# Three edits to an eight-stage decoder kernel: one block, row-wise ends of two gated stages, and biases and transposes moved to TensorE in the last stage

## The diff under test

1. There is one block for all stages. GpSimd clears the semaphores of stages 1 to 3 during stage 4; the engines enter stage 5 by waits on semaphores of stage 4 (`expert_rows_made`, `expert_rows_taken`, `early_cleared`).
2. In both gated stages the last pair is worked on in two row tiles, each 2 x 128 wide, and each row tile has its own bank and its own `y_made`.
3. In the last stage the two input biases are no longer broadcast tiles that VectorE and GpSimd add. The bias divided by the weight's step is split in three bf16 parts on GpSimd in stage 5 and stored as rows; the inverse of each row's step is split in three as well, and one matmul over the 9 products adds `inv * bias` to the bank. ScalarE's SiLU then reads the bank itself, and VectorE multiplies by the value bank itself. The rounded float32 values, which still have the magic number added, are turned by TensorE as float32; ScalarE subtracts the magic number as it copies them out to bf16. The product of the last quarter goes from GpSimd to VectorE. The filler counts become 38 and 10 instead of 32 and 46 (two matmuls each).

```diff
@@ gated_phase: scalar (vector is alike)
-        for p in range(pairs):
+        for p in range(LAST):
...
+        for r in range(NT):
+            silu_of_last(r)
+        wait(act, down_made, 2 * (LAST - 1))
+        for r in range(NT):
+            act.wait_ge(row_hid, per * (r + 1))
+            nc.scalar.copy(of_row(hid_h[:, LAST % 2], r), of_row(hid[:, LAST % 2], r)).then_inc(row_high, 1)
@@ gated_phase: tensor
+        def last_downs():
+            pe.wait_ge(hid_l_ready, LAST)
+            for r in range(NT):
+                for j in range(2):
+                    down_row(LAST - 1, j, r)
+                pe.wait_ge(row_low, r + 1)
+                for j in range(2):
+                    ins = down_row(LAST, j, r)
+                ins.then_inc(y_made, 1)
...
-        products(pairs - 2)
-        products(pairs - 1, pairs - 3, pairs - 2, pairs - 1)
+        products(LAST - 1)
+        products(LAST, LAST - 2)
+        last_downs()
@@ channel_attention_phase: gpsimd
+        for n in range(PARTS):
+            split(nc.gpsimd.tensor_copy(g.bias_parts[:, n], g.bias_rest[:]))
+            if n < PARTS - 1:
+                split(nc.gpsimd.tensor_tensor(g.bias_rest[:], g.bias_rest[:], g.bias_parts[:, n], ALU.subtract))
@@ channel_attention_phase: tensor
+        pe.wait_ge(g.early_cleared, 1)
+        pe.wait_ge(g.expert_rows_taken, NT)
@@ bit_phase: vector
-                nc.vector.tensor_scalar(qx[:, r], rnd[:, r], MAGIC_ROUND, 127.0, ALU.subtract, ALU.min).then_inc(
-                    q_ready, 1)
...
-            nc.vector.scalar_tensor_tensor(pre[:, r, half(i)], ps_g[i][:], scale[:, r, 0:1], g.bias[0][:, half(i)],
-                                           ALU.mult, ALU.add).then_inc(pre_ready, 1)
...
+        def inverse_parts():
...
+            step.on(nc.vector.tensor_copy(inv_parts[:, :, 0], each(inv[:])))
...
+            dve.wait_ge(parts_made, 1)
+            nc.vector.tensor_copy(inv_rows[:], ps_i).then_inc(inv_rows_ready, 1)
...
+            nc.vector.tensor_tensor(hid[:, r, half(i)], act_g[:, r, half(i)], ps_v[i][:], ALU.mult).then_inc(hid_ready, 1)
...
-                nc.vector.tensor_scalar(qh[:, r, half(i)], hid[:, r, half(i)], MAGIC_ROUND, 127.0, ALU.subtract,
-                                        ALU.min).then_inc(h_ready, 1)
@@ bit_phase: scalar
-                nc.scalar.activation(val[:, r, half(i)], ps_v[i][:], ACT.Identity, scale=scale[:, r, 1:2]).then_inc(
-                    val_scaled, 1)
...
+                nc.scalar.activation(act_g[:, r, half(i)], ps_g[i][:], ACT.Silu, scale=scale[:, r, 0:1]).then_inc(
+                    silu_ready, 1)
...
-                nc.scalar.copy(qht[:, r, blocks], ps_t[i][:, blocks]).then_inc(ht_ready, 1)
+                nc.scalar.activation(qht[:, r, blocks(i)], ps_t[i][:], ACT.Identity, bias=g.minus_magic[:]).then_inc(
+                    ht_ready, 1)
@@ bit_phase: gpsimd
-                nc.gpsimd.tensor_tensor(val[:, r, half(i)], val[:, r, half(i)], g.bias[1][:, half(i)],
-                                        ALU.add).then_inc(val_ready, 1)
...
-        gate_times_value(nc.gpsimd, NT - 1, 1).then_inc(last_hid_ready, 1)
@@ bit_phase: tensor
-        keep_busy(nc, g, ps_g[0][:, 0:C], 32)
+        keep_busy(nc, g, ps_g[0][:, 0:C], 38)
...
+        def bias(bank, n, r, i):
+            return nc.tensor.matmul(bank[:], inv_rows[:, r], g.bias_rows[:, n, half(i)], start=False, stop=True)
...
-        keep_busy(nc, g, ps_y[:, 0:C], 46)
+        keep_busy(nc, g, bank_q[:].rearrange("p j t -> p (j t)"), 10)
...
-                ins = nc.tensor.transpose(ps_t[i][:, j], qh[:, r, j * P:(j + 1) * P], g.ident_bf[:])
+                ins = nc.tensor.transpose(ps_t[i][:, k], hid[:, r, j * P:(j + 1) * P], g.ident[:])
```

More of the change, by code:

```diff
@@ L1192, in gated_phase @@
     ps_u = [ph.ps(f"u{i}", [P, W2]) for i in range(2)]
-    ps_y = ph.ps("y", [P, NT, C])
+    banks_y = [ph.ps(f"y{r}", [P, BANK]) for r in range(NT)]
+    ps_y = [bank[:, 0:C] for bank in banks_y]
     if routed:
@@ L1310, in _ @@
                                     ALU.subtract).then_inc(hid_l_ready, 1)
-        dve.wait_ge(down_made, tiles)
-        ys = [ps_y[:, r] for r in range(NT)]
-        if not routed:
-            for r in range(NT):
[L1315 to L1318, removed]
+        wait(dve, hid_l_ready, LAST - 1)
@@ new lines, in _ @@
+        wait(dve, down_made, 2 * (LAST - 1))
+        for r in range(NT):
+            dve.wait_ge(row_high, r + 1)
+            nc.vector.tensor_tensor(of_row(hid_l[:, LAST % 2], r), of_row(hid[:, LAST % 2], r),
+                                    of_row(hid_h[:, LAST % 2], r), ALU.subtract).then_inc(row_low, 1)
+        for r in range(NT):
+            dve.wait_ge(y_made, r + 1)
+            ys = ps_y[r][:]
+            if not routed:
+                nc.vector.tensor_tensor(scaled[:, r], ys, g.down[:], ALU.mult).then_inc(scaled_ready, 1)
+                dve.wait_ge(scaled_ready, r + 1)
+                ys = scaled[:, r]
+            add_tile(nc, dve, g, r, ys, g.gates[:, gate:gate + 1], x_done, stats_done)
@@ L1359, in combining, with down_row @@
             ins.then_inc(c_made, 1)
+        def down_row(p, j, r):
+            t = 2 * p + j
+            at = slice(j * ROWS + r * P, j * ROWS + (r + 1) * P)
+            for m, (ht, wt) in enumerate(((hid_h, g.high), (hid_h, g.low), (hid_l, g.high))):
+                ins = nc.tensor.matmul(ps_y[r], ht[:, p % 2, at], wt[:, t % ring, 2 * C:3 * C],
+                                       start=(t == 0 and m == 0), stop=(t == tiles - 1 and m == 2),
+                                       skip_group_check=True)
+            return ins
         def down_product(p):
@@ L1363, in down_product @@
             for j in range(2):
-                t = 2 * p + j
                 for r in range(NT):
[L1366 to L1371, removed]
-                ins.then_inc(down_made, 1)
+                    ins = down_row(p, j, r)
+                ins.then_inc(down_made, 1)
+        def last_downs():
+            pe.wait_ge(hid_l_ready, LAST)
+            for r in range(NT):
+                for j in range(2):
+                    down_row(LAST - 1, j, r)
+                pe.wait_ge(row_low, r + 1)
+                for j in range(2):
+                    ins = down_row(LAST, j, r)
+                ins.then_inc(y_made, 1)
         def products(p, *downs):
@@ L2042 @@
 HB = HID // P
+PARTS = 3
 BIT_NAMES = ("bit_gate_w", "bit_val_w", "bit_out_w")
@@ L2193, in _ @@
         inputs()
[L2194 to L2198, removed]
+        inverse_parts()
         product(0, 0)
-        after(step.n)
         half_peak(0, 0)
@@ L2215, in _ @@
         half_peak(1, 0)
-        dve.wait_ge(last_hid_ready, 1)
+        product(1, 1)
+        after(step.n)
+        guarded(1)
         half_peak(1, 1)
-        after(step.n - 1)
-        guarded(1)
         after(step.n)
@@ L2282, in _ @@
             ins.then_inc(qt_made, 1)
-        for r in range(NT):
-            pe.wait_ge(qt_ready, r + 1)
-            for i in range(2):
-                for bank, w, made, read in ((ps_g[i], gate_w, gate_made, pre_ready),
-                                            (ps_v[i], val_w, val_made, val_scaled)):
-                    wait(pe, read, 2 * (r - 1) + i + 1)
-                    for h in range(CH):
-                        ins = nc.tensor.matmul(bank[:], qxt[:, r, h], w[:, h, half(i)], start=(h == 0),
-                                               stop=(h == CH - 1))
-                    ins.then_inc(made, 1)
@@ L2293, in _, with product, gate @@
-        keep_busy(nc, g, ps_y[:, 0:C], 46)
+        def product(bank, w, r, i):
+            pe.wait_ge(qt_ready, r + 1)
+            for h in range(CH):
+                nc.tensor.matmul(bank[:], qxt[:, r, h], w[:, h, half(i)], start=(h == 0), stop=False)
+        def bias(bank, n, r, i):
+            return nc.tensor.matmul(bank[:], inv_rows[:, r], g.bias_rows[:, n, half(i)], start=False, stop=True)
+        def gate(r, i):
+            wait(pe, silu_ready, 2 * (r - 1) + i + 1)
+            product(ps_g[i], gate_w, r, i)
@@ new lines, in value @@
+        def value(r, i):
+            wait(pe, hid_ready, 2 * (r - 1) + i + 1)
+            product(ps_v[i], val_w, r, i)
+        gate(0, 0)
+        value(0, 0)
+        pe.wait_ge(parts_ready, 1)
+        for r in range(NT):
+            ins = nc.tensor.transpose(ps_i[:, r], inv_parts[:, r].rearrange("p a b -> p (a b)"), g.ident_bf[:])
+        ins.then_inc(parts_made, 1)
+        gate(0, 1)
+        pe.wait_ge(g.bias_rows_loaded, 16 * 2 * NP)
+        pe.wait_ge(inv_rows_ready, 1)
+        bias(ps_g[0], 0, 0, 0).then_inc(gate_made, 1)
@@ L2295, in transposes @@
+        bias(ps_v[0], 1, 0, 0).then_inc(val_made, 1)
+        bias(ps_g[1], 0, 0, 1).then_inc(gate_made, 1)
+        value(0, 1)
+        bias(ps_v[1], 1, 0, 1).then_inc(val_made, 1)
+        for i in range(2):
+            gate(1, i)
+            bias(ps_g[i], 0, 1, i).then_inc(gate_made, 1)
```

(66 more changed lines are left out.)

222 lines of the change are left out of this document (115 added, 107 removed).

## The program it belongs to

```python
# 4: experts (32 of width 96 and a shared one of 192)
g = jnp.einsum('td,edf->tef', x, wg); u = jnp.einsum('td,edf->tef', x, wu)
act = jax.nn.silu(g) * u
routed = jnp.einsum('tef,efd,te->td', act, wd, combine)
# 6: SwiGLU, width 704
hdn = jax.nn.silu(xf @ gate_w.T * gate_s) * (xf @ up_w.T * up_s)
out = hdn @ down_w.T * down_s
# 8: BitNet, width 1024
def bit_linear(x, w, b):
    gamma_x = jnp.clip(jnp.max(jnp.abs(x), axis=-1, keepdims=True), 1e-05, None)
    scale_x = 127.0 / gamma_x
    x_dq = jnp.clip(jnp.round(x * scale_x), -128.0, 127.0) / scale_x
    gamma_w = jnp.clip(jnp.mean(jnp.abs(w)), 1e-05, None)
    w_dq = jnp.clip(jnp.round(w / gamma_w), -1.0, 1.0) * gamma_w
    return jnp.einsum('bsd,hd->bsh', x_dq, w_dq) + b
gate = jax.nn.silu(bit_linear(x, gate_w, gate_b))
val = bit_linear(x, val_w, val_b)
return bit_linear(gate * val, out_w, out_b)
```

## Baseline

| what | value |
| --- | --- |
| median of 2 runs | 256.53 us (255.57 to 257.48) |
| profiled execution | 255.35 us, slowest core's span 253.5 us |
| spans of the 8 cores | 250.5 to 253.5 us |
| granted TensorE clock, mean per core | 0.977 to 1.0 |
| TensorE busy (matmul) | 220.9 us, 87% |
| VectorE / ScalarE / GpSimd busy | 166.7 / 134.6 / 109.6 us |
| last quarter of the span, TensorE busy tenths | 9 9 9 8 7 9 6 9 5 4 |

### Profiler output for the unedited kernel

How to read it: one execution, slowest core, us unless ns; L and a number is a source line. 1 busy time by engine, 2 the same in 40 slices (tenths; PEclk the granted TensorE clock), 3 DMA queues, 4 the chain that set the end, 5 groups by cost and what they waited for, 6 DMA issues and landing times. The chain is left out here.

```text
span 253.5 us, 6360 instructions; the slowest of 8 cores (250.5 to 253.5 us)
## 1 busy us (share of the span) xinstructions
PE 220.9 (87%) x2576; PEld 189.0 (75%) x2577; DVE 166.7 (66%) x389; ACT 134.6 (53%) x279; POOL 109.6 (43%) x115
## 2 busy tenths in 40 slices
PE   0158989999999979999998999999999879996954
PEld 0134589887989979999988776666899778893732
DVE  0899487655735577545565989987655565755891
ACT  2676470397424476556534167777764177732611
POOL 1584301297710099888811069800100492022920
PEclk9999999999999999999999999999999999997985
DMA  6999999997340025640002970000000000000001
GB/s 202 288 321 324 334 309 324 339 274 236 121 127 1 3 58 191 200 175 3 0 0 51 339 216 6 3 3 3 0 3 0 0 3 4 4 3 0 3 0 41
DMA packets 9292, 28.56 MB, mean 113 GB/s; under 512 B 1390, under 2 KB 2542, under 8 KB 8240
## 3 DMA queue, kind: packets, MB, share of 16 engines
q1 hardware_dynamic: 9024, 27.33, 34.4%
q0 software_dynamic: 240, 0.83, 1.1%
HBM read 27.90 MB, written 0.26 MB: 111 GB/s over the span
## 5 line engine op out<-in xcount | busy, mean ns | idle before, releaser
L1268 POOL TENSOR_TENSOR experts_low<-ahead_moe_raw,experts_high 128x768 fp32r<-128x768 f32 x18 | 34.8, 1949 | 21.4 <-ACT experts_high L1236 21.4
L187 PE MATMUL wkv_ps_free<-all_ones_bf 128*128 128x128 bf16 x304 | 21.1, 234 | 12.1 <-POOL wkv_shift L471 12.1
L187 PEld LDWEIGHTS wkv_ps_free<-all_ones_bf 128*128 128x128 bf16 x304 | 19.5, 106 | 15.4 <-issue 14.0
L1554 DVE TENSOR_REDUCE ca_neg_max<-ca_ps_m 128x2 fp32r<-128x512 f32 x32 | 20.5, 686 | 2.5 <-PE ca_ps_m L1675 2.4
L1629 ACT ACTIVATE ca_prob<-ca_ps_s 128x512 f32<-128x512 f32 x32 | 16.9, 600 | 7.3 <-PE ca_ps_s L1696 6.8
L1309 DVE TENSOR_TENSOR moe_hid_l<-moe_hid,moe_hid_h 128x512 fp32r<-128x512 f32 x13 | 13.8, 1061 | 8.9 <-ACT moe_hid_h L1259 8.9
L893 POOL TENSOR_TENSOR experts_low<-ahead_moe_raw,experts_high 128x768 fp32r<-128x768 f32 x8 | 16.3, 2066 | 1.2 <-DVE ret_yn L850 1.0
L1275 DVE TENSOR_TENSOR moe_silu<-moe_silu,moe_ps_u 128x512 f32<-128x512 f32 x13 | 8.9, 688 | 11.2 <-ACT moe_silu L1242 11.2
L1369 PE MATMUL moe_ps_y<-experts_high,moe_hid_h 128*128 128x256 f32 x52 | 14.8, 285 | 0.6 <-DVE moe_hid_l L1309 0.6
L1348 PE MATMUL moe_ps_g<-experts_xh,experts_high 128*128 128x256 f32 x52 | 14.2, 294 | 1.4 <-POOL experts_low L1268 1.3
L1259 ACT CAST moe_hid_h<-moe_hid 128x512 fp32r<-128x512 f32 x13 | 8.1, 622 | 13.6 <-DVE moe_hid L1296 13.6
(11 more groups left out here) (380 smaller groups left out, 661.1 us busy)
## 6 DMA issues: line engine op xcount, KB each, us to landing
ahead_moe_raw<-in_moe_w SPq DMA_DIRECT2D x13, 768.0 KB, 5.1
swi_w_swi_raw<-in_swi_w SPq DMA_DIRECT2D x1, 2304.0 KB, 9.0
wkv_xs<-in_x_all SPq DMA_DIRECT2D x4, 512.0 KB, 7.4
all_v<-in_ctx SPq DMA_DIRECT2D x2, 1024.0 KB, 13.2
all_vt<-in_ctx_t SPq DMA_DIRECT2D x1, 2048.0 KB, 24.9
all_bit_wq<-in_ca_k SPq DMA_DIRECT2D x1, 1024.0 KB, 17.8
ahead_ret_pack<-in_ret_pack SPq DMA_DIRECT2D x1, 1024.0 KB, 20.9
all_bit_raw<-in_bit_gate_w SPq DMA_DIRECT2D x1, 1024.0 KB, 23.7
```

The source lines that it names most:

```text
L187: nc.tensor.matmul(bank[:, 0:P], g.ones_bf[:], g.ones_bf[:], start=True, stop=True)
L1268: nc.gpsimd.tensor_tensor(g.low[:, t % ring], g.moe_raw[:, t % RAW], g.high[:, t % ring], ALU.subtract).then_inc(low_ready, 1)
L1554: nc.vector.tensor_reduce(neg_max[:, u % 2, :, m, MAXROW:MAXROW + 1], ps_m[(NBLK * u + m) % 3][:], AX.X, ALU.max, negate=True).then_inc(ma ...
```

## Measured

Run time went down by 2.7%.

The changed kernel takes 248.65 us, median of 11 runs, against 255.78 us, median of 10, for the kernel before. The ratio is 0.9726 with a 95% interval of 0.9699 to 0.9753, about 7 us.

A forecast was written before the change was run, and what follows sets the result against it. The prediction took a serial chain, carried by VectorE in the last stage, to set the end. Savings of 4.4 us there, 1.0 expert end, 1.1 SwiGLU end and 0.5 boundary sum to 7.0, giving 249.5 us, range 246.8 to 252.5.

The forecast's parts named there:

- First gate to first product: Last stage, first gate matmul to first gate-value product: 5.15 us falls to about 2.3 without bias passes, 2.8 us saved.
- First product to last rounding: Last stage's second stretch: 8.45 us falls to 7.5 without GpSimd beside it and VectorE doing all products, 0.9 us saved.
- Transposes: Both transposes of the last stage: a bf16 pass goes, slower float32 transposes come, 0.7 us saved net.
- The last stage: Sum of the last stage's three savings, 2.8, 0.9 and 0.7 us: 4.4 us.
- Expert stage's end: End of the expert stage, worked row by row: low parts about 0.9 us earlier, 1.0 us saved.
- boundary: The block's boundary, an idle of 0.59 us, goes nearly whole: 0.5 us saved.
- SwiGLU's end: SwiGLU's 12 last down products take 1.70 us; working row by row there saves 1.1 us.
- The clock, the rival for a slower kernel: Last stage, 72 fewer fillers: TensorE's clock may halve; with late bias rows this could cost 9 us, ending at 258.5.

## Review

### Why the prediction was right in its time and wrong in its terms

The forecast was 249.5 us, in a range of 246.8 to 252.5, with 0.70 for faster by over 2%. The measured time is 248.65 us, 2.7% faster. The idea held, that VectorE's chain in the last stage sets the time and that GpSimd lengthens it; the number came out near by luck, as the largest terms missed in opposite directions.

The main cause of the outcome is the last stage. It gives about 4.5 us of the 7: with the old last stage put back alone the kernel took 254.17 us, which is 0.9951 of the kernel before (its clock fell on more cores than before, so that the last stage looks larger by this ratio than it is). At a whole clock the stage fell from 25.35 to 21.45 us. Of these 3.9 us, 1.75 come from GpSimd no longer working beside VectorE: the kernel before, with GpSimd's value bias additions left out, its last product moved to VectorE and its output bias work held back, took 23.6 us in that stage. Conversely, five additions on GpSimd that nobody reads lengthened the changed kernel's stage from 21.45 to 23.7 us, through two VectorE steps that went from 0.16 to 1.05 and from 0.88 to 2.32 us. The other 2.15 us are the passes that are gone, less what replaced them; no run takes these apart. The Trainium skill, in "SBUF — State Buffer", section "SBUF: two separate sides", says that VectorE and GpSimd share a pair of ports, for which a VectorE instruction competes when it runs in a two-port mode, or when it reads two operands from SBUF while GpSimd reads SBUF too; whichever starts first holds the pair "for the whole instruction", and the other waits. The trace agrees in which instructions suffer: the product took 1.06 us with both operands in SBUF beside GpSimd and 0.69 with one of them in PSUM, and the peak over one operand kept 0.69 in both. It agrees in the waiting too: in three rows a small VectorE operation ended within 0.1 us of the end of a GpSimd instruction (at 240.82 and 240.81 us in the kernel before).

Point by point:

- **First gate to first product, 2.8 us forecast, 0.98 measured.** This term failed most. Its 5.15 us were read on a core whose granted clock stood at 0.61 over 231 to 234 us; on a core with a whole clock the stretch was 3.89. Of the 1.8 us too much, 1.26 come from that and 0.6 from the new stretch, which took 2.91 us, not 2.3: the four bias passes cost VectorE 3.24 us, but the chain of small operations on the inverse steps, their transposes and the bias matmuls took most of that place.
- **First product to last rounding, 0.9 us forecast, 1.90 measured.** The prediction saw that the roundings took 1.70 us beside GpSimd against 0.88, and named the company. It put too little on it: it did not price the same effect on the two first products (1.06 and 1.04 against 0.69) and on the step size of the hidden rows (0.33 against 0.16), which with the roundings make 1.7 us, and it had the pass of 0.76 us over bf16, which stood inside this stretch, under the transposes. Against that the product that moved to VectorE takes 0.7.
- **Transposes, 0.7 us net forecast.** The stretches with the input's transposes and with the last hidden ones were 0.33 and 0.28 us longer in the kernel before with GpSimd out of the way than in the changed one, 0.6 us together. This is about right, as long as the bf16 pass is counted in the point above.
- **A step that was in the code and not in the sum:** the wait that holds GpSimd's work on the output bias back until the input is rounded. Taking that one wait out again cost the last stage 0.7 us.
- **The last stage, 4.4 us forecast.** 3.9 us at a whole clock and 4.5 us over the cores. Three errors cancelled here: 1.8 us too much in the first term, 1.0 too little in the second, and the wait's 0.7 left out, while the store at the end took 0.3 longer.
- **Expert stage's end 1.0 us and boundary 0.5 us forecast.** Measured 0.8 and 0.35: with the last pair of both gated stages whole again the expert stage with the boundary took 66.3 to 66.4 us, against 65.5 to 65.6 in the changed kernel and 66.6 to 66.8 before. The low parts did come 0.9 us earlier, as the forecast said (61.9 us behind the router's means instead of 62.8).
- **SwiGLU's end, 1.1 us forecast, 0.7 measured.** Counted from the stage's means, the first low part was ready 0.4 us earlier (14.8 us instead of 15.2), not 0.9 as in the expert stage, and 18 down products in 2.41 us followed it where 12 in 1.70 us had. TensorE's last product so ended 0.3 us later than before (17.2 us instead of 16.9). The 0.7 us come from the adding: 2.6 us from the last down product to the next stage's means before, 1.7 after.
- **The clock, the rival for a slower kernel.** It went the other way. With 72 fewer filler matmuls behind the gate and value products (and 12 more ahead of the input's transposes) the clock stayed whole on the profiled core until its work was done. TensorE's waits ahead of the transposes, 1.7 us at the input and up to 1.8 at the hidden rows before, are gone there; its longest wait for another engine in the stage is 0.35 us. Before, 84 of 136 spans of a core had a mean clock under 0.99, and in 16 of 17 runs the slowest core was one of them; after, 1 of 88. With 52 more filler matmuls in the kernel before, the longest last stage fell from 27.7 to 25.9 us, the time of the slowest core by 0.3%, an interval that touches no change, and the mean of all core spans by 0.8 us (0.5 to 1.0). The clock is thus worth 0.5 to 0.8 us on the mean core.

The 0.15 us between channel attention and SwiGLU stay saved with the old last stage put back (40.6 to 40.7 us) and with the last pairs whole again (the same), and are absent in the kernel before, with more fillers or with GpSimd out of the way too, where there are two blocks (40.8 to 40.9); so they go with the single block, and with them the boundary gives the 0.5 us of the forecast. Which wait they come from is open.

What stays open is the difference between the stages' sum of 6.5 us and the 7.1 us of the medians. A part is the scatter of the kernel before: in two other sets of runs its medians were 255.3 and 255.5 us, not 255.8. The rest no run resolves: the third stage's means start anywhere from 45.7 to 49.7 us over the eight cores of the one profiled run after, in code that the change does not touch.

### What to carry to other kernels

Where VectorE carries the chain, work on GpSimd that nobody waits for soon is not free: hold it back to a stretch in which VectorE reads PSUM, reduces, or is idle (here it still meets small steps behind the input's rounding, and costs 0.3 to 0.4 us on two of eight cores), and look for VectorE rows of one shape with two durations in the profile. Before sizing a stretch from the slowest core, look at its granted clock; here a stretch of 5.15 us, read while the clock stood partly at half, was 3.89 us at a whole clock, and the saving in it was 0.98. Where a last pair is split by rows to start the end earlier, count the matmuls that now stand behind the first part: in the SwiGLU stage TensorE ended 0.3 us later by the split, and the gain came from the adding behind it.

### What the runs showed of the hardware

- Beside a GpSimd addition of 128x512 (1.34 us each), a VectorE operation on a single column, with two operands in SBUF, took 1.05 us instead of 0.16. How long such an operation takes goes by what is left of the GpSimd instruction and not by its own size: the one of 1.05 us ended with GpSimd's third addition (234.59 and, as an estimate, 234.65 us), the same operation in the kernel before took 0.33 us and ended with the fourth value addition (240.82 and 240.81), and a step size over two columns took 0.69 us instead of 0.17 and ended with GpSimd's additions (228.20 and 228.18). VectorE's rounding of 128x512 from SBUF to SBUF took 2.32 us for two instead of 0.88, and its product with one operand in PSUM did not notice.
- The same code lost TensorE's clock on some cores and not on others of one run. In the kernel before, TensorE had waited 1.7 us ahead of the last stage's input transposes on every core, and only core 6 then read 0.61 over the next three microseconds; at the end, behind waits of up to 1.8 us, cores 2, 3, 6 and 7 read 0.50 and the others 1.00. At equal code the last stage took 25.3 to 27.7 us. A delay of VectorE of 2.3 us, as by the five additions, cost up to 2.6 us more by the clock. The Trainium skill, in "TensorE: Matmul & The Clock Gate", section "Part 1: The HAM clock gate (the "warmup" mystery)", describes a gate that gives the array half or full rate by how busy it has been; the levels of 0.50 and 1.00 agree.
